# A vision tower with sparse attention and experts: matmuls spread over slots, eight buffers in the last stage, sign tiles moved forward

**Profile.** The page is one execution under the profiler, slowest core; times in us unless marked ns, Lnnn a source line. Parts: engine busy times, 40 slices in busy tenths (PEclk is TensorE's granted clock), DMA queues, the critical chain, the costliest instruction groups (busy, mean ns, idle before and its releaser), DMA issues.

```text
span 4788.1 us, 95050 instructions
## 1 busy us (share of the span) xinstructions
PE 3681.2 (77%) x23508; PEld 2985.1 (62%) x23508; DVE 3354.5 (70%) x14718; ACT 3252.3 (68%) x11822; POOL 2207.6 (46%) x4456
## 2 busy tenths in 40 slices
PE   4677778888888868888888886888888858787930
PEld 4555556666666657766666665776666646566830
DVE  2888888777787767777778777777777867651122
ACT  3877777777777757777777776777877747651223
POOL 4223345454545534545454553455545534354432
PEclk8777778888888978888888897888888868788975
DMA  3111123222323322322232332233222311124533
GB/s 41 24 19 24 24 47 64 53 54 58 63 61 63 62 35 59 63 57 51 56 63 62 63 63 33 59 63 62 48 56 61 63 31 48 49 60 125 150 98 105
DMA packets 826843, 280.03 MB, mean 58 GB/s; under 512 B 627214, under 2 KB 792785, under 8 KB 826388
## 3 DMA queue, kind: packets, MB, share of 16 engines
q1 hardware_dynamic: 782836, 233.91, 22.3%
q0 software_dynamic: 43552, 41.93, 5.2%
HBM read 204.71 MB, written 71.02 MB: 58 GB/s over the span
## 4 chain that ended last, share of the span: by engine, by line
PE 49%; ACT 23%; DVE 13%; issue 8%; SPq 2%; POOL 2%; DVEq 1%; DMA 1%; ACTq 0%; POOLq 0%; PEldq 0%
ACT signs L1286 13%; PE psM L1610 7%; PE psS L1510 7%; PE psM L1454 5%; PE psM L1598 5%; PE psX L1542 4%; PE psM L1599 4%; ACT E L1269 4%; DVE E L994 3%; ACT Pt L1301 3%; PE psM L1608 2%; PE psT L1525 2%; SPq L521 2%; PE psM L1652 2%; DVE work L942 2%
## 5 line engine op out<-in xcount | busy, mean ns | idle before, releaser
L1286 ACT ACTIVATE signs<-S,cur 121x196 bf16<-121x196 f32 (+1 forms) x3744 | 1671.4, 452 | 31.3 <-DVEq L932 30.6
L1510 PE MATMUL psS<-qk,qm 128*121 128x197 f32 (+1 forms) x2496 | 769.3, 476 | 217.5 <-ACT S L1259 212.5
L1510 PEld LDWEIGHTS psS<-qk,qm 128*121 128x121 f32 (+1 forms) x2496 | 635.6, 276 | 335.8 <-ACT S L1259 309.9
L763 POOL DMA_INDIRECT moe_sum<-my,ids_u x210 | 340.9, 1623 | 1069.0 <-issue 696.1
L1525 PE MATMUL psT<-ident,E 121*98 121x121 f32 (+1 forms) x2496 | 465.1, 322 | 448.8 <-DVE E L994 222.8
L1286 ACT ACTIVATION_READ_ACCUMULATOR signs<-S,cur 121x1 f32 (+1 forms) x3744 | 733.8, 196 | 0.0
L1525 PEld LDWEIGHTS psT<-ident,E 121*98 121x98 f32 (+1 forms) x2496 | 294.5, 149 | 603.0 <-DVE E L994 313.0
L994 DVE SCALAR_TENSOR_TENSOR E<-S,kth,E 121x196 f32<-121x196 f32 (+1 forms) x1248 | 505.3, 480 | 225.9 <-ACT E L1269 199.9
L1301 ACT ACTIVATE Pt<-psT 98x484 f32<-98x484 f32 (+1 forms) x672 | 361.0, 537 | 317.2 <-PE psT L1525 302.6
L942 DVE TENSOR_SCALAR_CACHE_REDUCE work<-S,cur 121x196 f32<-121x196 f32 (+1 forms) x1248 | 485.4, 406 | 95.2 <-issue 74.4
L1269 ACT ACTIVATE E<-S,nb 121x196 f32<-121x196 f32 (+1 forms) x1248 | 454.3, 447 | 62.0 <-issue 61.7
(11 more groups left out here) (293 smaller groups left out, 7315.7 us busy)
## 6 DMA issues: line engine op xcount, KB each, us to landing
w<-in_L_ffn_W_dram SPq DMA_DIRECT2D x105, 576.0 KB
w1A<-in_L_ffn_W_dram SPq DMA_DIRECT2D x105, 384.0 KB
xt<-in_x_dram SPq DMA_DIRECT2D x384, 98.0 KB
xin<-moe_in SPq DMA_DIRECT2D x105, 196.0 KB, 2.5
w1B<-in_L_ffn_W_dram SPq DMA_DIRECT2D x105, 192.0 KB
att_res<-h0s SPq DMA_DIRECT2D x32, 294.0 KB
hb<-att_res SPq DMA_DIRECT2D x32, 294.0 KB
moe_sum<-h SPq DMA_DIRECT2D x32, 294.0 KB
```

What stands on the lines that cost most here:

```text
L1286: act.activation(signs[0:R, t % 2, :], S[0:R, g, t, 0:TOK], ACT.Sign, bias=cur[0:R, g, 0, t:t + 1], scale=-1.0, accum_out=bal[0:R, g, t:t ...
L1510: ins = pe.matmul(psS[jj % 2][0:R, i, :], qm[:].rearrange("p h n -> p (h n)")[:, t * TR:t * TR + R], qk[:, 1, :], start=True, stop=True)
```

**Old kernel.**

| | kernel before |
|---|---|
| time, median of 3 runs (range) | 4790.45 us (4789.24 to 4800.23) |
| profiled execution: its time, its span | 4790.27 us, 4788.1 us |
| busy share of the span: TensorE, VectorE, ScalarE, GpSimd | 77%, 70%, 68%, 46% |
| three turns of the loop, 2270.2 to 2659.3 us | 389.1 us; TensorE busy 329.2, VectorE 303.0, ScalarE 297.5, GpSimd 199.5 |
| expert tiles behind the loop, 4388 to 4600 us | 212 us; TensorE busy 206.2 |
| last stage, 4600 to 4788 us | 188 us; VectorE busy 46.9, ScalarE 59.5, GpSimd 53.5 |

**Task.**

```python
h = tok_embed(x)               # 16x16 patches, layer norm, @ W (768 x 192) + b, layer norm
# attention, 12 heads of 16: of each score row only the 78 largest of 196 are kept
kth = jax.lax.top_k(attn_weights, max(1, int(0.4 * tgt_len)))[0][..., -1:]
sparse = jnp.where(attn_weights >= kth, attn_weights, min_val)
out = softmax(sparse) @ v @ W_proj + b_proj
h = _layernorm(h + out)
# experts: 8 of hidden size 768, the top 2 of each token, with softmax gates
acc = acc + (relu(flat_x @ W1e + b1e) @ W2e + b2e) * ge[:, None]      # for each expert
return _layernorm(h + acc)     # 64 images x 196 tokens x 192, float32
```

**Change tried.** Five things are changed. On TensorE, the down projection is cut into seven parts, one behind each slot of scores; the token matmuls are cut into six parts and the attention projection into four, each behind a slot of transposes. On ScalarE, in period 1, six tiles of the second count stand ahead of the copies of the values and of the transposed `h0`. The zero fills behind the loop wait for `end_ok`, which VectorE gives as soon as `end_i` is there, and no more for the finished table. The last stage has eight buffers, which lie in the memory of `S`, and not four, and a load follows five pairs ahead. Of a pair's four stores, ScalarE issues two and SyncE two.

```diff
+NR = 8
-        res = sb("res", [BT, 4, NB, EMB])
+        res = S[:].rearrange("p g t n -> p (g t n)")[0:BT, 0:NR * NB * EMB].rearrange("p (q b e) -> p q b e", b=NB, e=EMB)
...
-            sp.wait_ge(tab_ok, 1)
+            sp.wait_ge(end_ok, 1)
             for e in range(EX):
...
             sp.wait_ge(scat, 16 * 2 * NB * PAIRS)
+            sp.wait_ge(tab_ok, 1)
             for t in range(TAIL):
...
-                for im in range(2):
-                    for hf in range(2):
-                        dst = out[bass.ds(2 * k + im, 1), hf * BT:(hf + 1) * BT, :]
-                        sp.dma_start(dst.rearrange("o (h w) e -> w (o h) e", w=SIDE), res[:, q, 2 * im + hf, :]) \
-                          .then_inc(out_dma[q], 16)
+                for hf in range(2):
+                    dst = out[bass.ds(2 * k, 1), hf * BT:(hf + 1) * BT, :]
+                    sp.dma_start(dst.rearrange("o (h w) e -> w (o h) e", w=SIDE), res[:, q, hf, :]).then_inc(out_dma[q], 16)
...
-            with sp.Fori(0, PAIRS // 4 - 1) as m:
-                for q in range(4):
-                    k = 4 * m + q
+            with sp.Fori(0, PAIRS // NR - 1) as m:
+                for q in range(NR):
+                    k = NR * m + q
                     store(k, q)
-                    if q >= 2:
-                        sp.wait_ge(out_dma[q - 2], 64 * (m + 1))
+                    if q >= 3:
+                        sp.wait_ge(out_dma[q - 3], 64 * (m + 1))
                         sp.sem_inc(passed, 1)
-                        back(k + 2, q - 2)
+                        back(k + NR - 3, q - 3)
...
             one(dve.tensor_copy(end_i[:], posf[0:1, NB, :]))
+            dve.sem_inc(end_ok, 1)
...
                 if g == 1:
+                    if here:
+                        signs_of(k, g, 2, range(0, 6))
                     if has_after:
                         values(after[1], bank["vz", g])
...
                 if here:
-                    signs_of(k, g, 2, range(TILES))
+                    signs_of(k, g, 2, range(6 if g == 1 else 0, TILES))
...
                     ins.then_inc(out_ok, 1)
+                    act.wait_ge(out_ok, NR * m + q + 1)
+                    act.sem_inc(passed, 1)
+                    for hf in range(2):
+                        dst = out[bass.ds(2 * (NR * m + q) + 1, 1), hf * BT:(hf + 1) * BT, :]
+                        act.dma_start(dst.rearrange("o (h w) e -> w (o h) e", w=SIDE), res[:, q, 2 + hf, :]) \
+                           .then_inc(out_dma[q], 16)
...
+            def tokens(k, i, b0, j):
+                if j == 0:
+                    ma_wait(b0)
+                    pe.wait_ge(ma_free, free.now())
+                for n in (2 * j, 2 * j + 1):
+                    b, c = n // NC, n % NC
+                    ins = pe.matmul(psM[b0][0:BT, b * EMB:(b + 1) * EMB], xT[:, c, b * BT:(b + 1) * BT],
+                                    w_tok[:, CH * (c % 2) + c // 2, :], start=(c == 0), stop=(c == NC - 1))
+                if j == NC - 1:
+                    ma_done(ins, b0, y_evac, 2 * k + i + 1, 2, y_full)
...
                 for j in range(SLOTS):
                     if has_after:
                         scores(*after, j)
-                if has_step(kk, g, -1):
-                    past, r, _ = step_of(k, kk, g, -1)
-                    down(past, r, bank["down", g])
+                    if has_step(kk, g, -1):
+                        past, r, _ = step_of(k, kk, g, -1)
+                        down(past, r, bank["down", g], j)
...
-                if g == 1 and pair_ok(kk - 1):
-                    project(k - 1, bank)
...
-                if some:
-                    tokens(pair, image, bank["y", image])
                 for j in range(SLOTS):
                     if has_before:
                         p_transposes(*before, j)
+                    if some and j < NC:
+                        tokens(pair, image, bank["y", image], j)
+                    if g == 1 and pair_ok(kk - 1) and j < 4:
+                        project(k - 1, j // 2, j % 2, bank["att", j // 2])
```

More of the change, by code:

```diff
@@ L262, in vit_kernel @@
         my = sb("my", [128, 3, XB, EMB])
-        res = sb("res", [BT, 4, NB, EMB])
[L265 to L268, removed]
+        stB = sb("stB", [BT, NR, NB, 6])
+        mvB = sb("mvB", [BT, NR, NB, 2])
+        rsB = sb("rsB", [BT, NR, NB])
+        nmB = sb("nmB", [BT, NR, NB])
+        res = S[:].rearrange("p g t n -> p (g t n)")[0:BT, 0:NR * NB * EMB].rearrange("p (q b e) -> p q b e", b=NB, e=EMB)
         psS = [pb(f"psS{i}", [128, 2, TOK + 1]) for i in range(2)]
@@ L294, in vit_kernel @@
                                                   sem("fill_ok"))
-        tab_ok = sem("tab_ok")
+        tab_ok, end_ok = sem("tab_ok"), sem("end_ok")
         mx_in = [sem("mx_in0"), sem("mx_in1"), sem("mx_in2")]
@@ L303, in vit_kernel @@
         my_evac, stB_ok = sem("my_evac"), sem("stB_ok")
-        res_in = [sem(f"res_in{q}") for q in range(4)]
+        res_in = [sem(f"res_in{q}") for q in range(NR)]
         miss_ok, fb_c = sem("miss_ok"), sem("fb_c")
@@ L309, in vit_kernel @@
         out_ok = sem("out_ok")
-        out_dma = [sem(f"out_dma{q}") for q in range(4)]
+        out_dma = [sem(f"out_dma{q}") for q in range(NR)]
         def group_at(k, g, d):
@@ L517, in store @@
                 sp.sem_inc(passed, 1)
-                for im in range(2):
-                    for hf in range(2):
-                        dst = out[bass.ds(2 * k + im, 1), hf * BT:(hf + 1) * BT, :]
-                        sp.dma_start(dst.rearrange("o (h w) e -> w (o h) e", w=SIDE), res[:, q, 2 * im + hf, :]) \
-                          .then_inc(out_dma[q], 16)
+                for hf in range(2):
+                    dst = out[bass.ds(2 * k, 1), hf * BT:(hf + 1) * BT, :]
+                    sp.dma_start(dst.rearrange("o (h w) e -> w (o h) e", w=SIDE), res[:, q, hf, :]).then_inc(out_dma[q], 16)
             sp.wait_ge(h1_st, 16 * PAIRS)
             sp.wait_ge(add_done, 32 * (STEPS + TAIL))
-            for q in range(4):
+            for q in range(NR):
                 back(q, q)
-            with sp.Fori(0, PAIRS // 4 - 1) as m:
-                for q in range(4):
-                    k = 4 * m + q
+            with sp.Fori(0, PAIRS // NR - 1) as m:
+                for q in range(NR):
+                    k = NR * m + q
                     store(k, q)
-                    if q >= 2:
-                        sp.wait_ge(out_dma[q - 2], 64 * (m + 1))
+                    if q >= 3:
+                        sp.wait_ge(out_dma[q - 3], 64 * (m + 1))
                         sp.sem_inc(passed, 1)
-                        back(k + 2, q - 2)
-                for q in range(2, 4):
-                    k = 4 * m + q
+                        back(k + NR - 3, q - 3)
+                for q in range(NR - 3, NR):
                     sp.wait_ge(out_dma[q], 64 * (m + 1))
                     sp.sem_inc(passed, 1)
[L540 to L544, removed]
+                    back(NR * m + NR + q, q)
+            for q in range(NR):
+                store(PAIRS - NR + q, q)
+            for q in range(NR):
+                sp.wait_ge(out_dma[q], 64 * (PAIRS // NR))
         @block.gpsimd
@@ L819, in _ @@
             pool.sem_clear(pool_c)
-            with pool.Fori(0, PAIRS // 4) as m:
+            with pool.Fori(0, PAIRS // NR) as m:
                 chain.n = 0
-                for q in range(4):
-                    pool.wait_ge(stB_ok, 4 * m + q + 1)
+                for q in range(NR):
+                    pool.wait_ge(stB_ok, NR * m + q + 1)
                     pool.sem_inc(passed, 1)
@@ L1203, in _ @@
             dve.sem_clear(dve_c)
-            with dve.Fori(0, PAIRS // 4) as m:
+            with dve.Fori(0, PAIRS // NR) as m:
                 chain.n = 0
-                for q in range(4):
+                for q in range(NR):
                     dve.wait_ge(res_in[q], 16 * m + 16)
@@ L1404, in _ @@
                     mrelu(t, c)
-            with act.Fori(0, PAIRS // 4) as m:
-                for q in range(4):
-                    act.wait_ge(rsB_ok, 4 * m + q + 1)
+            with act.Fori(0, PAIRS // NR) as m:
+                for q in range(NR):
+                    act.wait_ge(rsB_ok, NR * m + q + 1)
                     for b in range(NB):
@@ L1544, in p_values, with project @@
                 ins.then_inc(ov_full, 1)
[L1546 to L1556, removed]
+            def project(k, im, hf, b0):
+                if im == 0 and hf == 0:
+                    pe.wait_ge(ot_ok, GROUPS * k + GROUPS)
+                if hf == 0:
+                    ma_wait(b0)
+                tok = slice(hf * BT, (hf + 1) * BT)
+                dst = psM[b0][0:BT, hf * EMB:(hf + 1) * EMB]
+                half = slice(64 * im, 64 * im + 64)
+                pe.matmul(dst, ot[:, im, tok], wpA[:], start=True, stop=False)
+                ins = pe.matmul(dst, ot[half, 2, tok], wpC[half, :], start=False, stop=True)
```

(20 more changed lines are left out.)

**Estimate beforehand.** No engine always busy in the loop; a chain of waits changing between TensorE, ScalarE and VectorE bounds it. 4790 - 120 (loop) - 10 (fills) - 35 (last stage) = 4625, said as 4630 us, between 4560 and 4725.

**After the run.** The edit cost 1.1% of the run time.

| | before | after |
|---|---|---|
| time, median (range) | 4790.17 us (4789.24 to 4800.23) | 4842.41 us (4838.78 to 4846.83) |
| ratio, 95% interval | | 1.0108 (1.0091 to 1.0125): 1.1% slower |
| profiled execution: its time, its span | 4790.27, 4788.1 us | 4839.95, 4838.2 us |
| busy TensorE, VectorE, ScalarE, GpSimd | 77%, 70%, 68%, 46% | 73%, 69%, 68%, 46% |
| three turns of the loop | 389.1 us | 399.3 us |

What follows compares the result with a forecast made beforehand.

Steps and rivals of the forecast that it cites:

- the price of the late tokens: Loop: VectorE waits some 4 us for tokens in period 0, 2 us in period 2; part slack, 4.5 us a turn deducted.
- the slots of transposes: Loop, TensorE: token matmuls spread there save perhaps 0.7 us in two periods, since ScalarE paces the transposes.
- the strongest way to the other side: VectorE's token wait lands fully, some 6 us a turn; slots and last stage gain nothing: 4970 us; slower 0.06.
- the sign of the six tiles: Period 1, ScalarE: six sign tiles of about 0.44 us fill its wait for the values, gaining 2.6 us a turn.
- a gain of 120 us forecast: Loop: 8.5 us a turn gained, 4.5 us taken off, 4 us kept; 120 us over some 30 turns.
- the sum: Whole kernel: 4790 less 120 for the loop, 10 for the fills and 35 for the last stage, 4625 us.
- TensorE's wait at the scores: Loop: down projection pieces behind the first two slots fill 1.5 us a period, 4.5 us a turn.
- The hand-over behind the loop: Behind the loop: zero fills, 8.34 us of issuing, run beside the table instead of behind it, saving 10 us.
- The last stage: End of kernel: with half the stores, ScalarE bounds at about 4.4 us a pair, 150 instead of 188 us; 35 us gained.

**Why the prediction was wrong.**

The forecast was 4630 us and a clear gain; measured were 4842.41 us against 4790.17 us before.

**The main cause.** In period 1 of every turn TensorE waits for VectorE, because VectorE in period 0 waits for the tokens. Spread behind the slots of transposes, the tokens are complete 5.6 us after VectorE's masks; VectorE takes its list in order, so its corrections of the guess, and the first one of period 1 with them, come later: 28.4 us behind the masks, where before it was 22.7 us. At that correction hang TensorE's gates in period 1: ScalarE's copies of the values and of `h0` (behind the six sign tiles), and, where the tiles stand in their old place, VectorE's own division of the attention sums. TensorE's idle time at these gates is 274 us in the whole run. With the tokens of period 0 in one block again it was 114 us and the kernel took 4682.30 us; with the six tiles moved back as well it was 69 us and 4634.54 us. With the tokens left spread, but 2.8 us of VectorE's wait filled by its own later work, the kernel took 4724.18 us. On top of the rest of the change neither part alone makes the kernel slower than before: it took 4764.66 us with the late tokens and the six tiles in their old place, and 4682.30 us with the tokens of period 0 in one block and the six tiles ahead. The late tokens used up 130 us of a gain of about 155 us, and the six tiles on top made it a loss. The Trainium skill says, in "PSUM — Partial Sum Buffer", section "Engine vs sequencer instructions", that the queues of ScalarE, VectorE and GpSimd are strict FIFO. The trace agrees: VectorE idles 5.62 us although the first guess and the division, further down its list, needed nothing of the tokens and ran in just that time once they were put ahead.

**The first step that failed: the price of the late tokens.** The prediction saw the wait, at "some 4 us" in period 0 and 2 us in period 2, and let 4.5 us a turn of it land, 135 us over 30 turns, part of it having slack; against that, the slots of transposes were to give back 1.4 us a turn. The waits were 5.6 and about 4 us. In period 0 there was no slack: the first correction came 5.7 us later. Spreading the tokens of period 0 alone cost 130 us where the six tiles stood in their old place, 160 us where they stood ahead. Nor did the slots give anything back in sum: TensorE waited 30.8 us at the transposes in three turns before and 37.1 us after, because the blocks that were moved away had covered its wait for VectorE's masks (8.6 us before, 36.1 us after, 28.4 us with the tokens of period 0 in one block again), and the prediction put that at nothing. In period 2 the step still got 3.8 us shorter; what its late tokens cost by themselves no run shows. That the wait lands in full was part of the strongest way to the other side that the prediction named.

**The second step that failed, and the larger miss: the sign of the six tiles.** They were to fill 2.6 us a turn of ScalarE's wait for the values, 78 us over 30 turns. But a tile of the second count needs VectorE's first correction, and the values do not; putting the tiles first made the copy of the values wait for VectorE. In the changed kernel ScalarE stood 8.72 us at the first of them, and TensorE 8.48 us for the copy behind them. Put alone into the kernel before, the six tiles cost 41 us; taken out of the changed kernel they gave back 78 us, and 48 us with the tokens in one block. From a gain of 78 us to a cost of 48 to 78 us this is 126 to 156 us of the 223 us by which the loop missed (a gain of 120 us forecast, a loss of 103 us measured).

**What the sum left out: the clock.** In the 9.3 us in which TensorE was busy for 0.82 us the granted clock was 0.66, and in the next 13.9 us 0.61. There the first six pairs of up matmuls came 0.85 us apart, the time of the lower level, 1.2 GHz; the last six, and in before, at 1.00, nearly all of them, came 0.43 us apart. The Trainium skill has this in "TensorE: Matmul & The Clock Gate", section "What's actually happening": an idle TensorE is throttled to 1.2 GHz, and activity releases it. The trace agrees, with 0.61 behind the wait and 1.00 at the same matmuls in before. No term of the sum had that. It remains with both parts put back, where the up matmuls run at 0.67 after a wait of 2.56 us. It shows best where the six tiles alone are put into the kernel before: TensorE's waits from the routing's position matmuls to the up matmuls of period 1 grew by 14 us over the run, the busy time of these matmuls by 63 us, and the kernel took 41 us longer.

**What held.** TensorE's wait at the scores fell from 21.8 to 14.9 us in three turns, and the steps from period 1 to 2 (41.2 to 38.9 us) and from 2 to 0 (45.3 to 41.5 us) shortened by 2.3 and 3.8 us. The hand-over behind the loop gained 9 us (10 forecast). The last stage took 146 us for 188 us, with 4.10 us a pair on ScalarE (150 us and 4.4 us forecast; the sum took 35 us for it, where 188 less 150 is 38). With the two harmful parts out, the rest of the change gave 3.25% (0.9675): about 104 us of it in the loop, 9 and 42 us behind it. That this kernel's 4634.54 us lies so near the 4630 us of the forecast is chance, as the forecast was for the kernel with both parts in it.

**What stays open.** How exactly the 41 us of the six tiles alone divide between the later copies and the lower clock wasn't separated; nor how the 104 us in the loop divide between the down projection, the attention projection and the tokens of period 2. Of the 118 us from VectorE's new order GpSimd's contention can have a part: of the 3.7 us by which the first correction came earlier, some 0.9 us aren't the wait.

**What to carry to other kernels.**

Before a block of matmuls is spread into another engine's gaps, look who takes its result next and what stands behind that in the taker's list: spreading them came with two of the three steps from period to period 2.3 and 3.8 us shorter, but one of the two token results so delayed cost 130 us and more over the run. Look also which wait the block covers where it stands: with the blocks gone from ahead of the transposes, TensorE waited 36.1 us for VectorE's masks in three turns, 8.6 us before. Before an operation is moved into an idle stretch, ask which wait it brings along, since everything behind it inherits that wait. Where a result must come late, first look whether the taker has independent work that can go ahead of it.

**What the runs showed of the hardware.**

TensorE's clock fell even after a short pause. With the six tiles alone in the kernel before, a pause of 0.91 us stood ahead of narrow matmuls (40 columns), and the 9.8 us from 2441.0 us on, some 2 us after the end of the pause, had a granted clock of 0.70; in before two pauses of 0.75 and 1.05 us at the up matmuls left it at 1.00. What tells the two apart these runs don't settle.

Some small operations of VectorE take ten times as long beside a wide operation of GpSimd. In the timeline of before:

```profile
2529.69 1.81 POOL L655 TENSOR_TENSOR h<-h,ln2b_bc 98x768 f32<-98x768 f32 x1
...
2529.73 1.81 DVE L916 COPY_PREDICATED hi<-few,cur 121x26 f32<-121x26 int32 x1
```

The same copy in period 2, with no such neighbour, took 0.19 us, and three operations of this correction of the guess, the third of period 0, are stretched to 1.7 or 1.8 us each at this place, one beside each of three wide operations of GpSimd. The Trainium skill's "Trainium Architecture — The Big Picture", section "What this means for kernel authors", says that VectorE and GpSimd share a pair of ports under an exclusive lock; the two ends, 0.04 us apart, fit that, though no run here isolates it. With the first guess and the division put ahead of the tokens in VectorE's list, those three operations took 0.1 to 0.2 us. But GpSimd's wide operations now ran beside three later operations of VectorE, which took 1.4 to 2.0 us where their neighbours of the same kind took 0.34 to 0.43 us:

```profile
2524.02 1.97 DVE L951 SCALAR_TENSOR_TENSOR work<-work,S 121x196 f32<-121x196 f32 x1
```
